# The softmax bias of two attentions: its multiplication on VectorE instead of GpSimd

## The edit

The multiplication moves from GpSimd's part of the step, where it stood first, to VectorE's, directly behind the maximum. VectorE waits for its own maximum, for 1/rms and for the exponentials of three units before.

```diff
@@ at_dve, step @@
                     eng.wait_ge(S["s_done"], n + 1)
                     wait(eng, S["nbias"], n - 3)
                     nc.vector.tensor_reduce(nmax[:, ug, :], heads(SB), AX.X, ALU.max, negate=True).then_inc(S["nmax"], 1)
+                    eng.wait_ge(S["nmax"], n + 1)
+                    eng.wait_ge(S["rms"], n + 1)
+                    wait(eng, S["p_exp"], n - 3)
+                    nc.vector.tensor_tensor(nbias[:, ug, :], nmax[:, ug, :], rms[:, ug, 0:HG], ALU.mult).then_inc(S["nbias"], 1)
                 if w_ is not None:
                     ln1_aggr(L + 1, w_)
                     ln1_eps(L + 1, w_)
@@ at_pool, step @@
                 if g_ == 0 and unit(L, t, g_, 0) and not (b == 0):
                     fill_ct(b)
-                u = unit(L, t, g_, SC)
-                if u:
-                    n, ug, par = u
-                    eng.wait_ge(S["nmax"], n + 1)
-                    wait(eng, S["p_exp"], n - 3)
-                    nc.gpsimd.tensor_tensor(nbias[:, ug, :], nmax[:, ug, :], rms[:, ug, 0:HG], ALU.mult).then_inc(S["nbias"], 1)
                 u = unit(L, t, g_, SQ)
                 if u:
                     n, ug, par = u
```

## What the kernel has to compute

```python
def attention(x, ctx, Wq, Wk, Wv, Wo, gq, gk):      # x: layer norm of the residual stream
    q = (x @ Wq).reshape(B, Sq, H, D)
    k = (ctx @ Wk).reshape(B, Skv, H, D)
    v = (ctx @ Wv).reshape(B, Skv, H, D)
    q = rmsnorm(q, gq)                              # q * rsqrt(mean(q*q) + eps) * gq
    k = rmsnorm(k, gk)
    scores = einsum("bqhd,bkhd->bhqk", q, k) / sqrt(D)
    attn = softmax(scores, axis=-1)
    return einsum("bhqk,bkhd->bqhd", attn, v).reshape(B, Sq, H * D) @ Wo

x = x + attention(layernorm(x), ctx, ...)           # layer 0
x = x + moe_28_experts_top6(layernorm(x), ...)
x = x + attention(layernorm(x), ctx, ...)           # layer 1
x = x + moe_7_experts_top2_and_shared(layernorm(x), ...)
```

## Where the time went without the edit

| | before |
|---|---|
| median of three runs | 1022.86 us |
| the profiled execution: its own time | 1019.59 us |
| its span | 1017.8 us |
| TensorE matmul busy | 863.4 us (85%) |
| VectorE busy | 673.2 us (66%) |
| ScalarE busy | 557.5 us (55%) |
| GpSimd busy | 564.0 us (55%) |

### One profiled run, no edit

One profiled execution on the slowest core, in us unless ns is written; L12 is line 12 of the kernel. 1 busy time (PEld: TensorE's weight loads), 2 busy tenths in 40 slices (PEclk: granted clock), 3 DMA queues, 4 the chain that ended last, 5 costly groups with the idle time before them and its releaser, 6 DMA issues.

```text
span 1017.8 us, 16019 instructions
## 1 busy us (share of the span) xinstructions
PE 863.4 (85%) x5086; PEld 725.9 (71%) x5086; DVE 673.2 (66%) x1409; ACT 557.5 (55%) x1414; POOL 564.0 (55%) x616
## 2 busy tenths in 40 slices
PE   4799999999547888888788188889889998899997
PEld 3689999998535555565456167778778988688886
DVE  6989988888394223322223478789879884677765
ACT  4888888886102323333224177667667873555552
POOL 4766556555014655565553777576665664636440
PEclk9999999999757999999999579899989999899999
DMA  9310000000023988988986300010000100001001
GB/s 317 96 45 7 6 7 1 7 6 7 11 98 120 290 280 272 306 279 282 328 283 204 90 21 22 22 32 22 21 23 7 56 2 32 32 32 63 31 0 42
DMA packets 42302, 96.76 MB, mean 95 GB/s; under 512 B 6025, under 2 KB 24849, under 8 KB 42225
## 3 DMA queue, kind: packets, MB, share of 16 engines
q0 software_dynamic: 16704, 62.83, 19.5%
q1 hardware_dynamic: 25520, 32.98, 9.5%
HBM read 83.86 MB, written 11.93 MB: 94 GB/s over the span
## 4 chain that ended last, share of the span: by engine, by line
PE 53%; DVE 13%; DMA 13%; POOL 9%; issue 8%; ACT 3%; SPq 0%; DVEq 0%; POOLq 0%; ACTq 0%
PE ps L233 13%; PE ps L234 13%; PE ps L235 12%; DMA F_sb<-w,w_row_sb 12%; PE ps L1052 5%; POOL F_sb L932 4%; PE ps L1068 3%; POOL small_sb L778 2%; PE ps L551 2%; PE ps L510 2%; PE ps L515 2%; DVE R_sb L1190 1%; POOL F_sb L780 1%; DVE x_sb L944 1%; DVE small_sb L687 1%
## 5 line engine op out<-in xcount | busy, mean ns | idle before, releaser
L233 PE MATMUL ps<-R_sb 128*128 128x256 f32 (+3 forms) x1064 | 362.2, 340 | 33.0 <-issue 5.3
L234 PE MATMUL ps<-R_sb 128*128 128x256 f32 (+3 forms) x1064 | 350.2, 329 | 0.0
L235 PE MATMUL ps<-R_sb 128*128 128x256 f32 (+3 forms) x1064 | 349.9, 329 | 0.0
L233 PEld LDWEIGHTS ps<-R_sb 128*128 128x128 f32 (+1 forms) x1064 | 210.2, 198 | 59.4 <-issue 20.1
L235 PEld LDWEIGHTS ps<-R_sb 128*128 128x128 f32 (+1 forms) x1064 | 209.9, 197 | 17.5
L234 PEld LDWEIGHTS ps<-R_sb 128*128 128x128 f32 (+1 forms) x1064 | 210.6, 198 | 13.2
L778 POOL TENSOR_TENSOR small_sb<-small_sb 128x8 f32<-128x8 f32 x64 | 105.7, 1651 | 75.7 <-DVE small_sb L689 75.6
L606 ACT ACTIVATE F_sb<-ps,small_sb 128x128 f32<-128x128 f32 x256 | 114.0, 459 | 45.1 <-POOL small_sb L772 44.8
L1052 PE MATMUL ps<-F_sb 128*128 128x352 f32 x300 | 108.6, 485 | 29.8 <-DMA F_sb<-w,w_row_sb 29.0
L911 POOL DMA_INDIRECT F_sb<-w,w_row_sb x75 | 71.0, 946 | 89.8 <-PE ps L1068 69.4
L1215 DVE TENSOR_TENSOR F_sb<-ps,F_sb 128x176 f32<-128x176 f32 x75 | 25.6, 341 | 117.2 <-ACT F_sb L1101 117.2
(11 more groups left out here) (190 smaller groups left out, 1670.8 us busy)
## 6 DMA issues: line engine op xcount, KB each, us to landing
ys<-F_sb SPq DMA_DIRECT2D x75, 128.0 KB, 4.1
F_sb<-w SPq DMA_DIRECT2D x8, 770.0 KB, 4.4
F_sb<-wo SPq DMA_DIRECT2D x4, 1024.0 KB, 9.0
F_sb<-wvT SPq DMA_DIRECT2D x4, 512.0 KB, 6.8
F_sb<-wq SPq DMA_DIRECT2D x4, 512.0 KB, 10.0
F_sb<-wq SPq DMA_DIRECT2D x2, 1024.0 KB, 9.8
F_sb<-w,w_row_sb POOLq DMA_INDIRECT x75, 6.3
F_sb<-xs,x_row_sb POOLq DMA_INDIRECT x75, 5.4
```

The source lines that it names most:

```text
L233: nc.tensor.matmul(out, lH, rH, start=start, stop=False, skip_group_check=True)
L234: nc.tensor.matmul(out, lH, rL, start=False, stop=False, skip_group_check=True)
L235: return nc.tensor.matmul(out, lL, rH, start=False, stop=stop, skip_group_check=True)
```

## Forecast, written ahead of the run

TensorE was taken to bound the first attention, a chain through VectorE and GpSimd the second. Losing 0 to 1 us in the first and gaining 7 x 0.25 = 1.8 us in the second gave 1021 us, range 1012 to 1028.

## On the chip

Run time went up by 0.81%.

The change makes the kernel slower: 1030.61 us (median of 20 runs) against 1022.72 us before (20 runs), a ratio of 1.0081 with a 95% interval of 1.0058 to 1.0103.

A forecast was written before the change was run, and what follows sets the result against it.

The forecast's parts named there:

- The size of the added instruction: VectorE, both attentions: the multiplication costs 0.17 us as the reciprocal does, 64 x 0.17 = 10.9 us more work, 5.4 each.
- The gain on ScalarE: Second attention: of ScalarE's 1.64 us wait, VectorE regains 0.41 us less 0.17; some 0.25 us in about seven tiles, 1.8 us.
- The later roots: Each step: both sums of squares are delayed behind the maximum, so GpSimd's reciprocal roots start some 0.2 us later.
- TensorE's wait for the second layer norm: TensorE's 14.7 us wait hangs on sums on VectorE that the change doesn't shorten.
- The first attention: First attention: VectorE's extra 5.4 us spread over its idle 5.79 us in every 50; 0, at most 1 us lost.
- The case that ends slower: If VectorE limits both attentions, all 10.9 us are added, giving 1034 us; slower by over 1% has chance 0.08.
- The condition for a gain of over 1%: Second attention: half of ScalarE's 37.7 us of waits for the bias would have to come back; chance 0.13.

## Review

### Why the prediction was wrong

The prediction was 1021 us, no change, in a range of 1012 to 1028 us; the kernel took 1030.61 us, 0.81% more than before (interval 0.58 to 1.03%).

The main cause is that the multiplication, once on VectorE, reads both of its operands from SBUF and is held there behind operations that GpSimd runs on tiles in SBUF. Ten of its 64 instances took 0.32 to 1.51 us instead of 0.164, all in the second attention, each ending 0.02 to 0.04 us behind the end of a GpSimd operation. With an instruction of the same size, place and waits that reads one operand from PSUM, none was held, even where it started inside a GpSimd operation; the second attention fell from 268.7 to 260.1 us, and the kernel took 1023.42 us. Of these 8.6 us, 5.7 lie in the five steps that had the long instances. In the second attention, 264.2 us before, the change lost 4.5 us where 1.8 us of gain was forecast.

Point by point:

- *The size of the added instruction.* The prediction charged it 0.17 us in every step, read from VectorE's reciprocal of the same shape. That is the step that failed. The reciprocal has one tensor operand in SBUF; the multiplication has two, and around the gathers GpSimd's operations run just behind the row maximum. The median was 0.164 us, five long ones took 1.27 to 1.51 us, and without the hold the steps with these five were 1.08 to 1.19 us shorter. An operation of the same kind was there to compare in the trace of before: VectorE's sum of gathered rows, with several SBUF operands, took 0.48 us in two cases and 1.64 us in a third that met GpSimd's normalization. The view of that line between 700 and 712 us of the kernel before (least, median and most in ns):

```profile
L944 DVE SCALAR_TENSOR_TENSOR x_sb<-F_sb,small_sb,x_sb x3: 478/483/1644, 705.3 to 706.3; 128x256 f32<-128x256 f32 x3
```

- *The gain on ScalarE.* Where the bias waited behind GpSimd's normalization, the exponentials had waited 1.64 us, and the prediction took 0.41 us of that as freed for VectorE, 0.25 us net a tile. They then waited 1.72 us: behind the same normalization, through the held multiplication instead of GpSimd's list. Where the hold is taken away, with one operand in SBUF, the second attention was 4.1 us shorter than before. Of that, 2.4 us lie in two steps in which TensorE's granted clock was at half for 6.8 us before and for 3.4 us there; that the missing wait made this isn't shown. The 1.7 us left come near the forecast 1.8 by luck: they are a larger gain, some 1.5 us in each of the three steps of this kind from the 9th to the 17th, less what the instruction's place cost.
- *The later roots.* The prediction named the delay of the sums of squares, 0.2 us a step, and left it out of the sum for the second attention. With the instruction in front of these sums, the last twelve steps, without gathers, took 1.1 us longer than before, and of four successive steps with gathers the first and third took some 0.20 and 0.45 us longer, with the held instances and without them. This is a second term that was put at nothing; that it is the roots that make it isn't shown.
- *TensorE's wait for the second layer norm.* It was to stay as it was, and did: 14.7 us in 5 pieces from 600 us on, before and after.
- *The first attention.* Forecast was nothing, at most 1 us. Its row maxima, first to last, span 209.8 us after and 208.2 before, and 209.5 to 209.8 in every kernel with the instruction on VectorE there, so 1.3 to 1.6 us are lost up to the last maximum. What follows it until the attention's end took 16.3 us after and 17.8 before; in the kernel that leaves the first attention as it was it took 19.4, so it says little that the attention ended at 269.7 us against 269.8. With the change in the second attention alone the kernel took 1029.78 us: the bulk of the loss isn't in the first.
- *The case that ends slower.* It was put down to VectorE as the limit in both attentions, 10.9 us more. With one operand in SBUF VectorE has 64 more instructions of 0.162 us at the same place, and the kernel took 1023.42 us, 0.22% more than before (interval -0.03 to 0.46%). It isn't the amount of work.
- *The condition for a gain of over 1%.* Half of ScalarE's 37.7 us of waits was to come back for it; 1% is 10.2 us, which is 27% of them.

The Trainium skill, page "SBUF — State Buffer", section "Who interferes with whom", says that a VectorE instruction with two SBUF inputs contends with a GpSimd instruction that reads SBUF, and that one with at most one SBUF input does not, outside its two-port modes. By that rule the multiplication is exposed and the variant with one operand in PSUM is not; the traces agree, with 1.51 us at most in the one and 0.164 us in the other. One instance doesn't fit: with the multiplication put behind the sums of squares, and two operands in SBUF, it started 0.22 us into GpSimd's reciprocal roots in the first attention and still took 0.16 us.

What the parts leave open: the second attention accounts for 4.5 us of the 7.9 us between the medians and the stretch behind it for 1.7 us. The rest, 1.7 us, is about what the first attention's row maxima lost, but also within what the first mixture of experts varies by (240.6 to 249.9 us over six profiled executions), and wasn't pursued.

### What to carry to other kernels

Before an instruction is moved to VectorE, count its operands in SBUF and look at what GpSimd runs at that moment: a tiny operation with two of them can take as long as GpSimd's (here 1.35 us instead of 0.164), and everything behind it in VectorE's list waits too. Take its price from an instruction with the same kinds of operands, not only the same shape, and look at the longest instance of it besides the mean. A wait that goes from one engine's list to another's is only shorter if what it stood behind no longer stands in its way.

### What the runs showed of the hardware

In the five long instances the multiplication's recorded start lies 0.18 to 0.28 us ahead of the operation that it then ends with: 710.29 us against 710.55 for the normalization, with a gather still in its issue until 710.54. At its usual 0.164 us it would have been done at 710.45, and in each of the five before that operation's recorded start. So either a recorded start doesn't say that the operands are being read, or the gather's issue held it already; which of the two isn't shown.

Not every GpSimd operation holds such an instruction. In the kernel with the multiplication behind the sums of squares one instance lies within GpSimd's reciprocal roots, 1.64 us on 128x8 elements in SBUF, and isn't held:

```profile
188.15 1.64 POOL L779 TENSOR_TENSOR small_sb<-small_sb 128x8 f32<-128x8 f32 x1 [3.21 <-DVE small_sb L689]
188.37 0.16 DVE L696 TENSOR_TENSOR small_sb<-small_sb 128x4 f32<-128x4 f32 x1 [0.30 <-issue]
```

The stretch behind the second attention was longer by 1.5 to 1.7 us in every kernel that has the instruction in front of the sums of squares (173.2 to 173.4 us from the last row maximum to the end, in four kernels), and 171.7 us in the two others. What differs there is TensorE's granted clock: in those four it fell to half, 1.2 GHz, 163.5 to 163.8 us behind the last row maximum, while the last matmuls were still to run; in the other two 169.3 and 169.6 us behind it, after them. Counted from the last row maximum, the 25th matmul from the end started 0.04 to 0.24 us later in those four than in the kernel before, and the very last 1.55 to 1.73 us later. Busy time in the kernel after, up to the fall and behind it (length, then busy us of TensorE, its weight loads, VectorE, ScalarE and GpSimd with their counts, granted clock, DMA share, GB/s):

```profile
1016.20:1021.90 5.70, 4.71 (x36) 4.41 (x36) 4.13 (x8) 1.51 (x2) 0.00 (x0) 1.00 0.01 1
1022.00:1025.40 3.40, 3.40 (x16) 3.40 (x17) 1.16 (x2) 0.00 (x0) 0.00 (x0) 0.51 0.38 129
```

And at the same distance from the last row maximum in the kernel before:

```profile
1004.10:1009.80 5.70, 4.86 (x37) 4.55 (x38) 4.30 (x7) 1.26 (x2) 0.00 (x0) 1.00 0.01 1
1009.90:1013.30 3.40, 2.83 (x24) 2.63 (x22) 1.38 (x4) 0.00 (x0) 0.00 (x0) 1.00 0.45 152
```

Ahead of the fall TensorE was busy 4.71 us of 5.70, against 4.86 before. Behind it, 16 matmuls keep it busy for 3.40 us at half clock; at full clock 24 take 2.83. Whether the change shifts this regularly or these four executions agree by chance isn't shown. The variant with one operand in SBUF has it too: of its 4.1 us in the second attention that leaves 2.4 us, yet its median lies 0.8 us above that of the kernel before. Of the 3.2 us between, 1.3 us may be the longer first attention; the rest isn't accounted for.
